# Transposing the embedding rows 64 rows at a time instead of 128

## The edit

A couple's transposes are split by sample rows: first the lower 64 rows of each 128 (`half` 0, array rows 0 to 63), then the upper 64 (`half` 1, array rows 64 to 127), each into its own half of the bank `t_ps`. The two halves of a couple go before two successive units, except for the first nine couples of the first sweep, where both stand before the same unit. Half 1 waits for half 0 on a new semaphore, half 0 waits for the copy of the couple before. ScalarE's copy is still one instruction for each couple, with a layout that puts the halves together again. The plan now runs backwards over both sweeps.

```diff
 def plan_transposes():
 
     at = [[] for _ in UNITS]
-    for s in range(len(SWEEPS)):
+    place = len(UNITS)
+    for s in reversed(range(len(SWEEPS))):
         need = {k: next(n for n, u in enumerate(UNITS) if u.sweep == s and u.k == k) for k in range(1, COUPLES)}
         need[0] = need[1]
-        place = len(UNITS)
         for k in reversed(range(COUPLES)):
-            early = need[k] if s == 0 and k < 9 else max(0, min(need[k] - 2, place - 1))
-            place = early
-            at[early].insert(0, (s, k))
+            if s == 0 and k < 9:
+                lower = upper = min(need[k], place)
+            else:
+                lower = max(0, min(need[k] - 2, place))
+                upper = max(0, lower - 1)
+            at[lower].insert(0, (s, k, 1))
+            at[upper].insert(0, (s, k, 0))
+            place = upper
     return at
...
-        t_ps = ctx.enter_context(nc.psum_tensor("t_ps", [P, BANK], F32))
+        t_ps = ctx.enter_context(nc.psum_tensor("t_ps", [P, 2, BANK // 2], F32))
...
             def keep_couple(s, k):
 
                 act.wait_ge(transposed, couples_before(s, k) + 1)
-                nc.scalar.activation(x_of(s)[:, k, :], t_ps[:, 0:WIDTHS[s]], COPY).then_inc(x_ready, 1)
+                nc.scalar.activation(
+                    x_of(s)[:, k, :].rearrange("p (c h n) -> p c h n", h=2, n=EMB),
+                    t_ps[:, :, 0:WIDTHS[s] // 2].rearrange("p h (c n) -> p c h n", n=EMB),
+                    COPY).then_inc(x_ready, 1)
...
-            def transpose(s, k):
+            def transpose(s, k, half):
 
                 c0, w = SWEEPS[s][0], SWEEPS[s][1]
-                pe.wait_ge(gathered[s][k], 16 * 2 * w)
+                rows = slice(half * EMB, (half + 1) * EMB)
                 before = couples_before(s, k)
-                if before:
-                    pe.wait_ge(x_ready, before)
+                if half == 0:
+                    pe.wait_ge(gathered[s][k], 16 * 2 * w)
+                    if before:
+                        pe.wait_ge(x_ready, before)
+                else:
+                    pe.wait_ge(half_transposed, before + 1)
                 for c in range(w):
-                    last = nc.tensor.transpose(t_ps[:, c * P:(c + 1) * P],
-                                               x_rows[:, c0 + c, k * P:(k + 1) * P], ident[:, :])
-                last.then_inc(transposed, 1)
+                    last = nc.tensor.transpose(t_ps[:, half, c * EMB:(c + 1) * EMB],
+                                               x_rows[rows, c0 + c, k * P:(k + 1) * P], ident[rows, rows],
+                                               tile_position=(half * EMB, 0))
+                last.then_inc(transposed if half else half_transposed, 1)
```

More of the change, by code:

```diff
@@ L226, in build @@
         ident_ready = sem("ident_ready")
+        half_transposed = sem("half_transposed")
         transposed = sem("transposed")
@@ L318, in _ @@
             for n in range(len(UNITS)):
-                for s, k in TRANSPOSES_AT[n]:
-                    keep_couple(s, k)
+                for s, k, half in TRANSPOSES_AT[n]:
+                    if half == 1:
+                        keep_couple(s, k)
                 for i in SUMS_AFTER[n]:
@@ L494, in _ @@
             for n in range(len(UNITS)):
-                for s, k in TRANSPOSES_AT[n]:
-                    transpose(s, k)
+                for s, k, half in TRANSPOSES_AT[n]:
+                    transpose(s, k, half)
                 contract(n)
```

## The computation

```python
# 512 samples, 32 features, embeddings of 64
e = jnp.stack([tbl_f[ids[:, f]] for f in range(32)], axis=1)       # (512, 32, 64)
row_idx, col_idx = np.triu_indices(32, k=1)                         # 496 pairs
z = jnp.einsum('bpe,fpe,bpf->bp', e[:, row_idx], kernel, e[:, col_idx])   # kernel (64, 496, 64)
h = jnp.concatenate([z, dense_ctx], axis=1)                         # 496 + 16 = 512
h = jnp.maximum(h @ W_top1 + b_top1, 0.0)                           # 512 -> 512
h = jnp.maximum(h @ W_top2 + b_top2, 0.0)                           # 512 -> 256
y = h @ W_top3                                                      # 256 -> 1
```

## Where the time went without the edit

| what | value |
|---|---|
| time, median of 3 runs | 253.34 us (252.72 to 255.22) |
| the profiled execution | 252.79 us, span 251.0 us |
| TensorE matmuls (PE) busy | 222.7 us, 89% |
| VectorE (DVE) busy | 152.2 us, 61% |
| GpSimd (POOL) busy | 121.5 us, 48% |
| ScalarE (ACT) busy | 21.5 us, 9% |
| transposes on TensorE (L410) | 64, busy 14.9 us |
| chain that ended last | PE 86%, POOL 6%, issue 3%, DMA 3% |

### Profiler output for the unedited kernel

One profiled execution on the slowest core, in us unless ns is written; L12 is line 12 of the kernel. 1 busy time (PEld: TensorE's weight loads), 2 busy tenths in 40 slices (PEclk: granted clock), 3 DMA queues, 4 the chain that ended last, 5 costly groups with the idle time before them and its releaser, 6 DMA issues.

```text
span 251.0 us, 3968 instructions
## 1 busy us (share of the span) xinstructions
PE 222.7 (89%) x1688; PEld 137.0 (55%) x1688; DVE 152.2 (61%) x154; ACT 21.5 (9%) x51; POOL 121.5 (48%) x133
## 2 busy tenths in 40 slices
PE   0024689999999999999999999999999999999896
PEld 0003465655555655655547865565655565565484
DVE  0001275677878788788763246778877976878300
ACT  2000010000000100000101211000001000000012
POOL 5777777777777777777777777700000000000000
PEclk9999999999999999999999999999999999999999
DMA  6999811111111111111111111100000000000000
GB/s 237 402 394 397 288 26 30 26 26 29 26 30 26 29 26 26 29 26 29 26 26 29 26 26 29 26 5 4 0 3 0 3 0 0 3 0 3 0 0 0
DMA packets 6594, 14.51 MB, mean 58 GB/s; under 512 B 2721, under 2 KB 2849, under 8 KB 6322
## 3 DMA queue, kind: packets, MB, share of 16 engines
q1 hardware_dynamic: 2482, 10.07, 10.5%
q0 software_dynamic: 4096, 4.20, 8.7%
HBM read 14.26 MB, written 0.00 MB: 57 GB/s over the span
## 4 chain that ended last, share of the span: by engine, by line
PE 86%; POOL 6%; issue 3%; DMA 3%; ACT 0%
PE y_ps L430 49%; PE z_ps L447 24%; POOL x_rows L256 6%; PE y_ps L462 6%; PE t_ps L410 4%; PE y_ps L477 3%; DMA x_rows<-tbl_dram,ids_sb 2%; PE y_ps L488 1%; DMA ids_sb<-ids_dram 1%; ACT h_t L309 0%; ACT x_t L286 0%; ACT y_sb L316 0%
## 5 line engine op out<-in xcount | busy, mean ns | idle before, releaser
L356 DVE TENSOR_TENSOR prod<-y_ps,x_t 128x1024 f32<-128x1024 f32 (+1 forms) x122 | 134.0, 1149 | 75.1 <-PE y_ps L430 75.1
L256 POOL DMA_INDIRECT x_rows<-tbl_dram,ids_sb x128 | 121.0, 945 | 40.1 <-issue 38.7
L430 PE MATMUL y_ps<-x_t,k_sb 64*128 64x256 f32 x1024 | 130.0, 396 | 4.4 <-issue 2.6
L430 PEld LDWEIGHTS y_ps<-x_t,k_sb 64*128 64x128 f32 x1024 | 97.7, 191 | 41.6 <-issue 20.0
L447 PE MATMUL z_ps<-prod,pick 128*32 128x512 f32 x496 | 62.3, 598 | 0.0
L410 PE MATMUL t_ps<-ident,x_rows 128*128 128x128 f32 x64 | 14.9, 317 | 20.9 <-DMA x_rows<-tbl_dram,ids_sb 20.9
L447 PEld LDWEIGHTS z_ps<-prod,pick 128*32 128x32 f32 x496 | 13.9, 109 | 30.5 <-issue 24.5
L286 ACT ACTIVATE x_t<-t_ps 128x256 f32<-128x256 f32 x32 | 12.3, 384 | 173.7 <-PE t_ps L410 173.7
L410 PEld LDWEIGHTS t_ps<-ident,x_rows 128*128 128x128 f32 x64 | 6.9, 149 | 33.3 <-issue 22.8
L462 PE MATMUL y_ps<-z_sb,w_sb 128*128 128x256 f32 x64 | 14.3, 382 | 0.7 <-issue 0.7
L462 PEld LDWEIGHTS y_ps<-z_sb,w_sb 128*128 128x128 f32 x64 | 12.0, 190 | 3.5 <-issue 1.9
(11 more groups left out here) (9 smaller groups left out, 1.1 us busy)
## 6 DMA issues: line engine op xcount, KB each, us to landing
k_sb<-kpairs_dram SPq DMA_DIRECT2D x3, 896.0 KB, 15.3
x_rows<-tbl_dram,ids_sb POOLq DMA_INDIRECT x128, 2.5
k_sb<-kpairs_dram SPq DMA_DIRECT2D x3, 640.0 KB, 9.2
k_sb<-kpairs_dram SPq DMA_DIRECT2D x2, 768.0 KB, 12.7
k_sb<-kpairs_dram SPq DMA_DIRECT2D x2, 512.0 KB, 5.5
k_sb<-kpairs_dram SPq DMA_DIRECT2D x1, 1024.0 KB
w_sb<-w_dram SPq DMA_DIRECT2D x1, 1024.0 KB
w_sb<-w_dram SPq DMA_DIRECT2D x1, 512.0 KB
```

Of the source, the lines that this page charges most:

```text
L256: nc.gpsimd.indirect_dma_start(x_rows[:, c, f * EMB:(f + 1) * EMB], None, tables[f], bass.IndirectOffsetOnAxis(ap=ids_sb[:, c, f:f + 1], a ...
L356: nc.vector.tensor_tensor(prod[:, at:at + u.size].rearrange("p (j r n) -> p j r n", j=2, r=u.r), y_ps[:, slot, :, 0:half].rearrange("p j ( ...
L430: last = nc.tensor.matmul(y_ps[:, slot, bank, i * w:(i + 1) * w], k_sb[rows, at * P:(at + 1) * P], x[rows, k, :], start=True, stop=True, t ...
```

## Forecast, written ahead of the run

TensorE's order was taken to bound the kernel from about 27 us on. A gain of about 1 us against new waits of +1.8 and +1.8 us gave +2.6 us, 256.0 us, between 251.5 and 259.0.

## On the chip

Run time went down by 0.64%.

The changed kernel took 251.3 us (median of 20 runs, 250.63 to 253.72) against 253.19 us for the kernel before in the same comparison: ratio 0.9936, 95% interval 0.9918 to 0.9954, so 0.6% faster. The profiled execution went from 251.0 to 249.4 us of span, 1.6 us less.

The account below looks back on a forecast made before the run.

Parts of the forecast that it names:

- What bounds the kernel: From about 27 us on TensorE's order bounds the kernel; changes to its stream reach the end almost one for one.
- The price before: Couple of full-array transposes: holds the next contraction back 0.36 us, plus 0.21 us where it splits a stretch, 0.57 us.
- The price after: Four half transposes, 0.107 us per weight load, about 0.5 us per couple; gain about 1 us over 23 interleaved couples, uncertain by 2.
- The first nine couples: Second half waits for the first: about 0.3 us more in each of six couples from 27 us on, +1.8 us.
- The waits for the copy: Start of second sweep: three times a couple's first half waits for ScalarE's copy, 0.60 us each, +1.8 us.
- The other side: Half transposes wholly beside the other half's contractions: 0.4 us back per couple for 23, 248 us; faster by over 1%: 0.12.

## Review

### Why the prediction was wrong

The prediction was 256.0 us, 1% slower, between 251.5 and 259.0 us; measured were 251.3 us, 0.6% faster.

**The main cause.** A transpose over all 128 rows, set into a stream of 64-row contractions that run two at a time, breaks that stream: the two transposes of a couple cost about 0.57 us there, of which only about 0.2 us are the transposes (issuing them twice in the same place cost 4.6 us over 23 couples, 0.20 us each; in the trace 0.22 us) and 0.35 us the break (breaking the stream twice for each couple, with the same two transposes, cost 7.7 us, 0.33 us each). In the 64-row form each half takes its transposes in its own turn while the other half goes on, and the couple costs 0.29 us in the stretch at 67 to 72 us. That it is the form and not the new places: with 128-row transposes the kernel took 260.7 us, with 64-row ones in the same places 250.5 us. Over 23 couples the form brought 4.7 us by the two traces, and two losses took 3.1 us of it back.

The Trainium skill says of this on the page "TensorEngine Tiling (Array Packing)", section "Tiling Modes", that going from one tiling mode to another drains TensorE, and that different tiles can execute in parallel. The traces agree: 0.47 us for one 128-row transpose between 64-row contractions, against 0.11 us for one behind another, and contractions that start at 70.55, 70.76 and 70.98 us, their usual 0.216 us apart, while the other half makes its transposes at 70.70 and 70.75 us.

**What bounds the kernel: right.** TensorE's order sets the end from the first gathers on; the 2.1 us of waits and the 0.35 us of each further break (7.7 us for 23) moved the end almost one for one.

**The price before: right.** The 0.57 us that the prediction read for a couple that splits a stretch of contractions is what the doubled transposes and the doubled breaks add up to.

**The price after: the step that failed.** The prediction put each half transpose at the 0.107 us of a weight load of 128 columns and had the pair on the upper half hold back the lower half's contraction, 0.5 us a couple and a gain of only 1 us (by its own figures 23 x 0.07 = 1.6 us). In the trace the second transpose starts 0.06 us after the first (69.72 and 69.78 us): the first one's weights are loaded from 69.51 us on, beside the contractions before it, and the second one's load begins only 0.05 us ahead of its transpose (69.73 and 69.78 us), so a half transpose behind another took 0.06 us and not 0.107 us. And the other half goes on: a contraction starts at 69.73 us, between the two, and beside the upper half's transposes the lower half's contractions keep their 0.216 us. The couple cost 0.29 us there instead of 0.5 us, and the gain was 4.7 us instead of 1 us: 3.7 of the 4.7 us between 256.0 and 251.3 us. The average of 0.2 us a couple is below the 0.29 us saved in that stretch mainly because of the start of the second sweep: the 15 couples outside 118 to 156 us gained 0.28 us each, the eight within it 0.5 us in all beyond the waits. Why these gained so little is open. For one other low gain, 0.11 us between 79 and 83 us, there is a likely cause: the weight loads of the next contractions began 0.11 us after the VectorE product that frees their part of `y_ps`.

**The first nine couples: right in kind, too high.** The prediction charged 1.8 us for the wait between the halves. The traces show 0.96 us up to the ninth couple; with these nine in the old form the kernel took 250.1 us, 1.2 us less. An exposed couple took 1.19 instead of 0.96 us, 0.23 us more and not 0.3, and one of the six was made up just before 33 us, where TensorE's pace doubled at almost the same time in both traces (32.8 and 32.7 us) and the changed kernel, which was later by then, had more of its contractions still to do.

**The waits for the copy: right.** Three waits of 0.6 us were predicted for the start of the second sweep; there were 0.62, 0.59 and 0.59 us and a fourth of 0.30 us that it did not foresee. With one unit of contractions between couples TensorE waited 0.3 us in all, and the part of the span behind the first nine couples was 2.2 us shorter (the kernel took 250.5 us, from four times between 249.1 and 251.4 us).

**The other side.** The prediction's strongest way to a faster kernel was this very mechanism, transposes beside the contractions of the other half, at 248 us. It is what happened, to about half of that extent: 4.7 us gained where it would have been 0.4 us for each of 23 couples, 9.2 us.

### What to carry to other kernels

An instruction that uses the whole array, set into a stream of instructions that use a part of it, should be priced with the break it makes, read as the time between the neighbours less their own pace, and not by its busy time: busy time of the transposes rose here by 5.3 us while the kernel became faster. If such an instruction can be had in the form of the stream around it, that can be worth more than the number of instructions (here twice as many), and where there is no stream around it (the couples that stand exposed) the old form was better here, by 1.2 us; the new form had a wait between its halves there, and what is the wait's share was not measured. When a plan that spaces work out is rewritten, look where two of its pieces meet in one place: a `place` for a `place - 1` cost 2 us here.

### What the runs showed of the hardware

The two halves of the array were not held to the program's order against each other: a contraction started 0.05 us ahead of a transpose that stands before it in the program (69.73 and 69.78 us). By the beat of the starts the two belong to different halves.

TensorE's rate can come late. In the traces contractions start 0.21 us apart on average at first and 0.108 us apart from some moment on. That moment was 32.8 us in the kernel before, 32.7 us in the changed one, and 38.2 us in the profiled run with one unit between couples, where sixteen contractions took 3.61 us at 34.95 us and 2.00 us at 39.58 us; the changed kernel had them at 2.00 us from 34.29 us on. The profile gives a granted clock of 1.00 throughout, but the first record of it in each of these three traces stands at that moment, so the 1.00 before it rests on no record. Half the pace is what the lower of the clock's two levels (1.2 and 2.4 GHz) would give; no record shows that level there. Until then the engine had worked in short pieces, with four waits for gathers between 0 and 28 us. Coming 5.5 us late cost that run about 2 us of 250, as much as the effect that was being measured. Two of the twenty runs of the changed kernel (253.61 and 253.72 us) lie as far above the others and may be of this kind; they were not traced.
